# A scan over rows on one core: groups of 4, 8, 9, 9 and 8, 8, 9, 9 images instead of eight groups of 8

**Profile.** How to read it: one execution, slowest core, us unless ns; L and a number is a source line. 1 busy time by engine, 2 the same in 40 slices (tenths; PEclk the granted TensorE clock), 3 DMA queues, 4 the chain that set the end, 5 groups by cost and what they waited for, 6 DMA issues and landing times.

```text
span 2024.2 us, 28167 instructions
## 1 busy us (share of the span) xinstructions
PE 1954.2 (97%) x8806; PEld 1657.6 (82%) x8806; DVE 1789.8 (88%) x3444; ACT 1600.2 (79%) x2910; POOL 564.0 (28%) x317
## 2 busy tenths in 40 slices
PE   2699999999999999999999999999999999999998
PEld 0578888888888888888888888888888888888887
DVE  6988988889988988898999888898998888898887
ACT  7799999998989878987798889898656665666653
POOL 3122222222222222222222222222222222222223
PEclk6799999999999999999999999999999999999999
DMA  9755756665666445655565655557233423342322
GB/s 395 300 174 177 222 169 206 196 204 212 195 190 207 152 159 182 206 180 177 185 206 177 194 165 184 173 186 226 98 106 132 153 98 120 126 145 98 123 98 74
DMA packets 217508, 352.62 MB, mean 174 GB/s; under 512 B 8336, under 2 KB 200848, under 8 KB 217360
## 3 DMA queue, kind: packets, MB, share of 16 engines
q1 hardware_dynamic: 217360, 350.82, 52.8%
HBM read 232.83 MB, written 117.96 MB: 173 GB/s over the span
## 4 chain that ended last, share of the span: by engine, by line
PE 94%; DVE 2%; DMA 2%; issue 1%; ACT 1%; SPq 0%; POOLq 0%; POOL 0%; DVEq 0%; ACTq 0%
PE y_ps L463 56%; PE minus_ps L463 19%; PE one_ps L463 19%; DMA xr<-in_x 2%; DVE bn L757 1%; ACT xn L582 0%; DVE z L860 0%; DVE e L870 0%; DVE xn L938 0%; DVE z L872 0%; SPq L330 0%; DVE middle L881 0%; ACT unused L630 0%; DVE z L856 0%; DVE e L888 0%
## 5 line engine op out<-in xcount | busy, mean ns | idle before, releaser
L443 POOL TENSOR_TENSOR xr<-positive,xr 128x800 f32<-128x800 f32 (+1 forms) x292 | 545.1, 1867 | 1398.4 <-DVE middle L881 1050.2
L463 PE MATMUL y_ps<-ends,w 128*128 128x264 f32 (+3 forms) x3504 | 788.8, 382 | 2.3 <-DVE ends L895 2.3
L582 ACT ACTIVATE xn<-xr,norm 128x102 f32<-128x102 f32 x1520 | 776.4, 583 | 2.4 <-DVE norm L819 2.4
L463 PEld LDWEIGHTS y_ps<-ends,w 128*128 128x128 f32 x3504 | 658.2, 190 | 107.2 <-issue 3.9
L463 PE MATMUL y_ps<-e,w 128*128 128x264 f32 (+3 forms) x1752 | 438.6, 387 | 5.7 <-DVE e L870 4.7
L463 PE MATMUL one_ps<-middle,w 128*128 128x264 f32 (+3 forms) x1752 | 438.4, 386 | 1.5 <-ACT plus_one L594 1.3
L463 PE MATMUL minus_ps<-middle,w 128*128 128x264 f32 (+3 forms) x1752 | 437.2, 386 | 2.6 <-DVE part L832 2.6
L463 PEld LDWEIGHTS y_ps<-e,w 128*128 128x128 f32 x1752 | 329.8, 190 | 69.2 <-DVE e L870 8.0
L463 PEld LDWEIGHTS minus_ps<-middle,w 128*128 128x128 f32 x1752 | 330.7, 191 | 62.3 <-DVE part L832 3.0
L463 PEld LDWEIGHTS one_ps<-middle,w 128*128 128x128 f32 x1752 | 330.0, 190 | 62.8 <-DVE middle L881 2.1
L607 ACT ACTIVATE positive<-y_ps 128x272 f32<-128x272 f32 (+1 forms) x292 | 155.1, 531 | 282.0 <-DVE z L860 267.7
(11 more groups left out here) (67 smaller groups left out, 698.5 us busy)
## 6 DMA issues: line engine op xcount, KB each, us to landing
out<-xr SPq DMA_DIRECT2D x95, 1200.0 KB, 6.6
xr<-in_x SPq DMA_DIRECT2D x93, 1200.0 KB, 8.8
stat_in<-in_x SPq DMA_DIRECT2D x116, 900.0 KB, 5.6
xr<-in_x SPq DMA_DIRECT2D x12, 900.0 KB, 10.9
out<-xr SPq DMA_DIRECT2D x3, 400.0 KB, 3.7
xr<-in_taps SPq DMA_DIRECT2D x1, 576.0 KB, 10.1
bias_col<-in_bias SPq DMA_DIRECT2D x1, 0.5 KB, 11.4
```

What stands on the lines that cost most here:

```text
L443: nc.gpsimd.tensor_tensor(x_row(c, n, lo, hi), positive[lane][:, lo:hi, :], x_row(c, n, lo, hi), ALU.add).then_inc(row_final[lane], 1)
L463: return nc.tensor.matmul(bank, weight, moving, start=start, stop=stop, skip_group_check=True)
L582: last = nc.scalar.activation(rows_n, rows, ACT.Identity, scale=norm[c][:, g % 2, 0, b:b + 1], bias=norm[c][:, g % 2, 1, b:b + 1])
```

**Starting point.**

| what | value |
|---|---|
| median of 3 runs | 2025.3 us (2024.76 to 2027.59) |
| the profiled execution: its time / its span | 2025.94 us / 2024.2 us |
| PE busy | 1954.2 us (97%) |
| DVE busy | 1789.8 us (88%) |
| ACT busy | 1600.2 us (79%) |
| POOL busy | 564.0 us (28%) |
| granted TensorE clock, mean | 0.984 of full |
| matmul instructions | 8806 |
| HBM read / written | 232.83 MB / 117.96 MB |

**Computes.**

```
x: [64, 128, 36, 100] f32, kernel: [128, 9, 1, 128] f32, bias: [128]
def _gn(v, G=32, eps=1e-5):            # v.reshape(B, G, C // G, H, W)
    m = mean over (C // G, H, W);  s = var over the same
    return (v - m) / sqrt(s + eps)
def step(carry, x_row):                # for each of the 36 rows, in order
    inp = x_row + carry
    out = relu(conv_row(inp) + bias)   # 9 taps along W, padding 4, 128 -> 128 channels
    return out, out
result = x + scan(step, 0, rows of _gn(x))
```

**Modification.** The groups of chain 0 become 4, 8, 9 and 9 images (30 in all), those of chain 1 become 8, 8, 9 and 9 (34 in all); the program still has 144 rows per chain. Chain 0's first 4 images run alone on lane 0 for three rows (`LEAD` = 3) while chain 1's first group is loaded and reduced. In steps 3 to 35 lane 0 has 4 images and lane 1 has 8; from step 36 both have 8, and from step 72 (lane 0) and step 75 (lane 1) both have 9. The last three rows of chain 1 are split over the lanes as 4 and 5 images. The three normalisation parts of a chunk follow the group's size. The readings for the third groups start at step 33 for both chains (before: 32 for chain 1, 49 for chain 0), those for the fourth groups 36 steps later, and every third step takes three of them throughout (before: only in the first 36 steps). POOL normalises the second chunk of chain 0's first group. Waits on counts are rewritten for a lane that starts late. Everything else stays.

```diff
     CHAINS = (0, 1)
-    G = 8
-    GROUPS = IMAGES // (len(CHAINS) * G)
+    SIZES = ((4, 8, 9, 9), (8, 8, 9, 9))
+    assert sum(map(sum, SIZES)) == IMAGES
+    GROUPS = len(SIZES[0])
+    MOST = tuple(max(sizes) for sizes in SIZES)
+    G = max(MOST)
     ROWS = GROUPS * H
...
     LANES = (0, 1)
-    LEAD = 2
+    LEAD = 3
     STEPS = ROWS + LEAD
-    MIDDLE = G // 2
-    HALVES = ((0, MIDDLE), (MIDDLE, G))
+    MIDDLE = SIZES[1][-1] // 2
+    HALVES = ((0, MIDDLE), (MIDDLE, SIZES[1][-1]))
+
+    def lanes(step):
+        return LANES if step >= LEAD else LANES[:1]
 
 
     def work(lane, step):
-        if step < LEAD:
-            return (0, step) + HALVES[lane]
         if step < ROWS:
-            return (lane, step - LEAD * lane, 0, G)
+            n = step - LEAD * lane
+            return (lane, n, 0, SIZES[lane][n // H])
         return (1, step - LEAD) + HALVES[lane]
+
+
+    def nth(lane, step):
+        return step + 1 - LEAD * lane
+
+    def last_lane(step):
+        return lanes(step)[-1]
...
     def read_from(c, g, first):
         step = first
-        for j in range(2 * G):
+        for j in range(2 * SIZES[c][g]):
             for squares in (False, True):
-                while len(readings[step]) == (3 if step < H and step % R == 1 else 2):
+                while len(readings[step]) == (3 if step % R == R - 1 else 2):
                     step += 1
                 readings[step].append((c, g, j, squares))
+        assert step < H * (g - 1) + AGGREGATE + LEAD * c
 
     read_from(0, 1, LEAD + 1)
     read_from(1, 1, LEAD + 1)
     for g in range(2, GROUPS):
-        read_from(1, g, H * (g - 1) - 4)
-        read_from(0, g, H * (g - 1) + AGGREGATE - 2 * G)
+        read_from(1, g, H * (g - 2) + AGGREGATE + LEAD + 1)
+        read_from(0, g, H * (g - 2) + AGGREGATE + LEAD + 1)
 
 
 
     def norm_part(c, k, at):
-        if c == 0 and k == 1:
-            return (0, G) if at == R - 1 else (0, 0)
-        return ((0, 3), (3, 6), (6, 8))[at]
+        size = SIZES[c][k // CHUNKS]
+        return ((0, (size + 2) // 3), ((size + 2) // 3, (2 * size + 2) // 3), ((2 * size + 2) // 3, size))[at]
...
+            def normalise_second(b):
+                for rows, rows_n in image_planes(0, 1, b):
+                    last = nc.gpsimd.tensor_scalar(rows_n, rows, norm[0][:, 0, 0, b:b + 1],
+                                                   norm[0][:, 0, 1, b:b + 1], ALU.mult, ALU.add)
+                last.then_inc(second_normalised, 1)
+
             clear_rows(0)
-            for b in range(G):
+            for b in range(SIZES[0][0]):
                 copy_rows(0, b)
             clear_rows(1)
-            for b in range(5):
+            copy_rows(1, 0)
+            copy_rows(1, 1)
+            pool.wait_ge(stats_step[0], STAT_STEPS)
+            for b in range(0, SIZES[0][0], 2):
+                normalise_second(b)
+                normalise_second(b + 1)
+                copy_rows(1, 2 + b // 2)
+            final(0, 0)
+            for b in range(2 + SIZES[0][0] // 2, SIZES[1][0]):
                 copy_rows(1, b)
-            final(0, 0)
-            for b in range(5, G):
-                copy_rows(1, b)
-            final(1, 0)
             for step in range(1, STEPS):
-                for lane in LANES:
+                for lane in lanes(step):
...
-            take_sum(1, 0, halves_1[0])
+            take_half(1, halves_1[0])
             roots(0, 0)
-            take_square_sum(1, 0, halves_1[0])
+            take_sum(1, 0, halves_1[1])
             act.wait_ge(rows_cleared, 1)
-            act.wait_ge(rows_copied, copies_by(0, G - 1))
+            act.wait_ge(rows_copied, copies_by(0, SIZES[0][0] - 1))
             act.wait_ge(stats_step[0], STAT_STEPS)
-            for first, end in FIRST_NORM:
-                normalise(0, 0, first, end).then_inc(first_norm_ready, 1)
-            take_sum(1, 0, halves_1[1])
+            normalise(0, 0, 0, FIRST_NORM[0]).then_inc(first_norm_ready, 1)
+            take_square_sum(1, 0, halves_1[1])
             act.wait_ge(weights_loaded, 32)
+            take_sum(1, 0, halves_1[2])
             take_one(0, 0)
-            take_square_sum(1, 0, halves_1[1])
-            take_one(1, 0)
-            take_half(1, halves_1[2])
+            take_square_sum(1, 0, halves_1[2])
+            take_sum(1, 0, halves_1[3])
             positive_part(0, 0)
-            take_sum(1, 0, halves_1[3])
-            positive_part(1, 0)
             take_square_sum(1, 0, halves_1[3])
             take_one(0, 1)
-            take_sum(1, 0, halves_1[4])
-            take_one(1, 1)
-            take_square_sum(1, 0, halves_1[4])
-            for j in halves_1[5:]:
-                take_half(1, j)
+            take_half(1, halves_1[4])
             positive_part(0, 1)
-            positive_part(1, 1)
+            take_half(1, halves_1[5])
+            take_one(0, 2)
+            take_half(1, halves_1[6])
+            take_half(1, halves_1[7])
+            positive_part(0, 2)
             roots(1, 0)
             act.wait_ge(rows_cleared, len(CHAINS))
-            normalise(1, 0, *FIRST_NORM_1).then_inc(first_norm_ready, 1)
+            normalise(1, 0, 0, FIRST_NORM[1]).then_inc(first_norm_ready, 1)
...
+            normalise_first(0, range(FIRST_NORM[0], SIZES[0][0]))
             dve.wait_ge(planes_written, 1)
-            for lane in LANES:
-                dve.wait_ge(first_normalised, lane + 1)
-                dve.wait_ge(first_norm_ready, lane + 1)
-                row_begins(lane, 0)
-            take_pieces(1, halves_1[0], 1, PIECES)
-            row_ends(0)
-            for lane in LANES:
-                row_begins(lane, 1)
-            take_pieces(1, halves_1[1])
-            take_pieces(1, halves_1[2])
-            row_ends(1)
-            for j in halves_1[3:7]:
-                take_pieces(1, j)
+            dve.wait_ge(first_normalised, 1)
+            dve.wait_ge(first_norm_ready, 1)
+
+
+            def row_alone(step, *pieces):
+                row_begins(0, step)
+                last_difference(0, step)
+                end_streams(0, step)
+                take_pieces(1, *pieces[0])
+                outer_outputs(0, step)
+                inner_outputs(0, step)
+                take_pieces(1, *pieces[1])
+
+            row_alone(0, (halves_1[0], 1, PIECES), (halves_1[1],))
+            row_alone(1, (halves_1[2],), (halves_1[3],))
+            row_alone(2, (halves_1[4],), (halves_1[5],))
+            take_pieces(1, halves_1[6])
             put_together(1, pieced[1][:-1])
             take_pieces(1, halves_1[7])
```

More of the change, by code:

```diff
@@ L75, in sources @@
             return []
-        return [(s, max(lo, a), min(hi, b)) for s in LANES for sc, sn, a, b in [work(s, step - 1)]
+        return [(s, max(lo, a), min(hi, b)) for s in lanes(step - 1) for sc, sn, a, b in [work(s, step - 1)]
                 if sc == c and max(lo, a) < min(hi, b)]
     def readers(lane, step):
-        return [r for r in LANES if step + 1 < STEPS and lane in [s for s, _, _ in sources(r, step + 1)]]
+        return [r for r in lanes(step + 1)
+                if step + 1 < STEPS and lane in [s for s, _, _ in sources(r, step + 1)]]
     def before_next_group(c, step):
@@ L131, in per_lane @@
             return [make(f"{name}{lane}") for lane in LANES]
-        xr = per_chain(lambda n: sb(n, [C, XS, G, R * W]), "xr")
-        xn = per_chain(lambda n: sb(n, [C, NS, R, M, S]), "xn")
+        xr = [sb(f"xr{c}", [C, XS, MOST[c], R * W]) for c in CHAINS]
+        xn = [sb(f"xn{c}", [C, NS, R, M, K * MOST[c]]) for c in CHAINS]
         positive = per_lane(lambda n: sb(n, [C, G, W]), "positive")
@@ L278, in place_half, with first_order @@
             latest[slot] = (c, g, j)
-        FIRST_ORDER = list(range(2 * G - 4)) + [2 * G - 4, 2 * G - 2, 2 * G - 3, 2 * G - 1]
-        FREE_ORDER = (6, 4, 5, 0, 1, 2, 3)
-        for i, j in enumerate(FIRST_ORDER):
+        def first_order(c):
+            count = 2 * SIZES[c][0]
+            return list(range(count - 4)) + [count - 4, count - 2, count - 3, count - 1]
+        for i, j in enumerate(first_order(0)):
             place_half(0, 0, j, i % WEIGHTS_SLOT)
-        for i, j in enumerate(FIRST_ORDER):
-            place_half(1, 0, j, FREE_ORDER[i % FIRST_SLOTS])
+        for i, j in enumerate(first_order(1)):
+            at = i % FIRST_SLOTS
+            place_half(1, 0, j, (2 * SIZES[0][0] + at - 1) % WEIGHTS_SLOT if at else WEIGHTS_SLOT)
         last_first = list(latest)
@@ L296, in copies_by @@
         def copies_by(c, b):
-            return G * c + b + 1
+            return SIZES[0][0] * c + b + 1
         def loads_of(c, k):
@@ L303, in summed @@
         def summed(c, g):
-            return range(G) if g else range(0, G, 2)
+            return range(0, SIZES[c][g], 1 if g else 2)
         def summed_before(c, g):
@@ L311, in conv_scan_kernel @@
         WEIGHT_STEPS = 6
-        WEIGHTS_BEHIND = 9
+        WEIGHTS_BEHIND = 2 * SIZES[0][0] - 5
         @block.sync
```

(111 more changed lines are left out.)

68 lines of the change are left out of this document (34 added, 34 removed).

**Outcome.** Change in run time: +1.4%.

The changed kernel takes 2053.9 us (median; 2052.8 to 2054.0), the kernel before 2025.0 us beside it: a ratio of 1.0139, 95% interval 1.0127 to 1.0152. It is slower by 29 us. The profiled execution's span went from 2024.2 to 2052.2 us.

The account below looks back on a forecast made before the run. TensorE was taken to bound the kernel with both chains running, except ACT at 10.7 us in 12-image steps. 2025 - 18 + 3.3 + 1.5 + 20 gave about 2031, stated as 2030 us, range 2012 to 2044.

Parts of the forecast that it names:

- its likeliest case: Whole kernel: slower by over 0.2%, chance 0.48, against 0.29 for faster by over 0.2% and 0.23 for within 0.2%.
- TensorE's pace: Steps with both chains running: 13.38 us for 16 images with nothing idle, 0.836 us per image-row, 10.03 us for 12 images.
- DVE's loop through lane 1: 12-image steps without readings: input, streams, outer outputs, then lane 1's end products on DVE, estimated at 10.4 us a step.
- ACT's load: 12-image steps: readings 4.3 us, normalisation 4.0, positive parts about 1.1 and 0.7, bias steps 0.6; expected 10.7 us a step.
- The end of the thin stage: Last 6 of the 33 steps with 12 images: each loses 0.4 us against TensorE's 10.03 us.
- 20 were predicted: All 33 steps with 12 images: 27 lose 0.65 us each and 6 lose 0.4, adding 20 us.
- The start: Beginning of two-lane work: 12 images needed instead of 16, so it begins at 72 us instead of 90.3, -18 us.
- The 3.3 us for four fewer image-rows: Before two-lane work begins: 12 image-rows are done by then instead of 16, adding 3.3 us.
- The end was put at 1.5 us: Last rows of the kernel: the third split row adds about 1.5 us.
- The groups of 9: Later steps with groups of 9 images: they stay bound by TensorE, with no time added.
- The strongest way to the other side: 12-image steps: ACT and DVE keep up, 10.03 to 10.15 us a step, about 2013 us in all; no separate chance given.

**Why the prediction was wrong.**

The prediction said 2030 us, range 2012 to 2044; the kernel took 2053.9. It had the direction, and slower was its likeliest case, but the time lies outside the range, and what it had named as the limit wasn't it.

- **The main cause of the outcome: a step of 12 images is paced by the serial row of the 8-image lane, 11.0 us, and not by any engine's load.** For 33 steps the changed kernel runs one row of 4 images (lane 0) beside one row of 8 (lane 1), where it ran 8 and 8 before. That took a quarter of TensorE's work out of a step (10.03 us left), but nothing out of lane 1's row: its middle products on TensorE, DVE's outer outputs, its end products on TensorE, the input row and the first stream on DVE and the next row's products follow each other and take 11.04 us in the trace. Cutting ACT's statistics readings by 85 us left 26 such steps at 286.25 us to the digit; taking two thirds of lane 0's matmuls away left them at 285.8 us; 6 and 6 images instead of 4 and 8 brought them to 277.0. DVE's work for both lanes, 9.4 us a step, was cut by no run; the trace has DVE idle inside the row, waiting for lane 1's products. Steps 3 to 35 lost 43.2 us against TensorE's pace, 36.4 more than the corresponding loss before, and that is larger than everything the earlier start gained.
- **The step that failed: the limit of such a step was taken from engines' loads, ACT's at 10.7 us, which was named as what binds, and DVE's loop through lane 1 at 10.4.** In their place the runs showed lane 1's serial row, 11.0 us. The loop was near it, but listed the input row, the streams, the outer outputs and the end products, and left out lane 1's middle products on TensorE, 4.29 us (159.25 to 163.54 us), which stand between the streams and the outer outputs. DVE waits for them: it is idle for 0.45 us just before lane 1's outer outputs. Without this wait the round would take about 10.6 us, an estimate from the same trace (11.04 less 0.45); for its 10.4 the prediction gave no rows. A second wait that it left out is smaller: lane 1's next products also wait until ACT has taken the positive part out of the bank that they overwrite. It starts 0.32 us after the input row's end, as ACT is still normalising, and ends 0.10 us after the stream that the products need; it delays them by about 0.17 us in most steps.
- **ACT's load was about right in size and didn't matter.** It was put at 10.6 us of work a step (its terms add up to 10.7) and measured 10.4. With 6 and 6 images, where the serial row is shorter, the steps came to 10.65 us with ACT 97.9% busy. With 4 and 8 images it is hidden behind the serial row. The Trainium skill, "Perfetto Trace Analysis", section "Identifying the Most-Contended Engine", has the bottleneck found by occupancy, and for TensorE by the share of its weight loads instead of its matmuls. In this stage ACT is busy for 94.9%, DVE for 85.6% and the weight loads for 83.5%, so ACT would be named, and the run differs from it: taking 31% of its work off ACT left the 26 steps at 286.25 us. Taking 21% off TensorE's busy time moved the 26 steps by 0.5 us.
- **The end of the thin stage was costed too low.** Steps 30 to 35, in which statistics of the next groups are finished, had been put at 10.4 us each. They took 11.8 (70.55 us for six). The trace shows two things in them: DVE's small statistics instructions (0.15 to 0.17 us each) stand in its order ahead of lane 0's next input row, and in four of the six steps lane 1's positive part ends 0.6 to 0.7 us after the stream that the next products read, as ACT is late. With the readings cut to one column the first of the six fell from 11.9 to 11.3 us and the others stayed. How the excess divides between the two wasn't tested. The six steps lost 10.4 us against TensorE's pace, steps 4 to 29 lost 25.4 (1.0 a step), and the first two-lane step 0.7 more than the first two had lost before: together the 36 us where 20 were predicted.
- **The start had the right size, and in part by luck.** Two-lane work was predicted 18 us earlier, as 12 images have to be loaded instead of 16, and came 17.1 us earlier. But the number of images isn't what sets it: with first groups of 6 and 6, again 12 images, it began at 83.2 us and not 73.3, and with first groups of 8 and 8 and the same new start at 102.4 us and not 90.3. What the traces show is the wait of the first row for its own group: it starts at 39.4 us behind four images, at 49.5 behind six, and at 58.7 behind eight (53.3 in the kernel before). From the first row to two-lane work it is 33.9 us after and 37.1 before. The 3.3 us for four fewer image-rows done by then follow from the counts.
- **The end was put at 1.5 us and measured 0.7.** The groups of 9 were said to stay bound by TensorE. They do, at 15.05 us a step in most, but every third step takes about 0.1 us more and the ends of groups more than before, so steps 36 to 143 lose 10.0 us where all the steps behind the first two two-lane ones lost 5.5 before. The prediction had no term for it. I read this from the traces only and ran nothing on it.
- **The strongest way to the other side**, the thin stage at 10.03 to 10.15 us a step and 2013 us in all, wasn't near: even with equal lanes and ACT relieved, a step took 10.35 us.

The prediction's sum adds up to 2031.8 us, where it wrote about 2031 and said 2030; that is small beside the miss.

What stays open: why TensorE's pace with 6 and 6 images is 10.28 us in two steps of three and not 10.03, what makes the third longer, and why with the new start and eight images the first row begins 5.4 us later than before.

**What to carry to other kernels.**

When independent serial chains are interleaved to hide each other's latency, a step can't be shorter than one chain's own round, whatever work is taken out of the other. So before a step is thinned, follow one lane once around, with every reader of a buffer that the next round overwrites, and compare that with the thinned step; here 11.0 us against 10.03. Work removed should come off the longest chain, and busy shares near 95% on two engines don't show that either one binds.

**What was not expected of the hardware.**

- The time of a step doesn't shrink quite in proportion to its images: 60 matmuls took 13.38 us for 16 images before, and 10.35 us for 6 and 6 with PE 99.6% busy, where 12/16 of 13.38 is 10.03.
- The length of the serial row is very stable. With 85 us less ACT work it stayed at 286.25 us for 26 steps, and with a third fewer matmuls it moved by 0.5 us.
- With lane 0's matmuls cut to a third, PE was busy for 76% both in steps 4 to 29 and in steps 30 to 35, but the granted clock was 1.00 in the first stretch, the full level, and 0.93 on average in the second. In the second the steps are uneven, 11.4 to 13.3 us; what lowered the clock wasn't tested.
